# Second attention: first keys ahead of the maxima, the last queries' low half behind the shift, the output product in two column halves

## The edit

On TensorE the 12 products of the first key tile are issued before the wait for the first queries, and the projections between the maxima move up by one job. On VectorE the low half of the last group's queries is taken behind the shift. The output product fills two banks of PSUM, one for each half of its columns; the first 27 of its 36 steps are done for half 0, then the transposes of the last group, then 27 steps for half 1, then the last 9 for each half. VectorE adds the residual and takes bn_stats of each half by itself, and the last layer starts with the aggregation of both. The fillers ahead of the last layer's first transposes are 21 instead of 17.

```diff
--- before.py
+++ after.py
@@ -1237,7 +1237,7 @@
         self.wsg, self.wsu = (sb(n, [P, I], F32) for n in ("wsg", "wsu"))
         self.wsd, self.norm_w = (pool16(2 * D).bitcast(F32) for n in range(2))
         self.wmax, self.wscale, self.winv = (sb(n, [P, self.NI], F32) for n in ("wmax", "wscale", "winv"))
-        self.rows = sb("rows", [self.NI, P], F32)
+        self.rows, self.stats = sb("rows", [self.NI, P], F32), sb("stats", [P, 2, 6], F32)
         self.given = norm_w
         self.scale_dram = nc.dram_tensor("f1_scales", (self.NI, P), F32, kind="Internal").ap()
 
@@ -1249,7 +1249,7 @@
         self.s_pad, self.s_step, self.s_wq, self.s_wq1 = (sem(n) for n in ("pad", "scale_step", "wq", "wq_second"))
         self.s_turned, self.s_placed, self.s_flip, self.s_flipped, self.s_scales = (
             sem(n) for n in ("turned", "placed", "flip", "flipped", "scales"))
-        self.steps = 0
+        self.s_stats, self.steps = sem("stats"), 0
 
     def raw_of(self, g):
         G = self.groups[g]
@@ -1660,9 +1660,10 @@
                     queries(0)
                 if 2 <= k < 2 + L.NKT:
                     keys(k - 2)
-                if k >= 7 and (k - 7) % 3 == 0:
+                if k in (7, 10):
                     queries(1 + (k - 7) // 3)
             shift(0)
+            queries(G - 1)
             for t in range(TT):
                 values(t)
             for e in range(NE):
@@ -1673,9 +1674,12 @@
                 take([turn for turn in plan[e - 1] if turn[0] == "A"])
                 side.on_dve(dve, e)
             take(closing)
-            dve.wait_ge(s_y, 1)
-            dve.scalar_tensor_tensor(x_sb[:, 0, :], psum[:, 0, :], 1.0 / L.so, x_sb[:, 0, :], ALU.mult,
-                                     ALU.add).then_inc(s_done, 1)
+            for h in range(2):
+                cols = x_sb[:, 0, h * D // 2:(h + 1) * D // 2]
+                dve.wait_ge(s_y, h + 1)
+                dve.scalar_tensor_tensor(cols, psum[:, h, 0:D // 2], 1.0 / L.so, cols, ALU.mult, ALU.add).then_inc(s_done, 1)
+                dve.wait_ge(s_done, h + 1)
+                dve.bn_stats(side.stats[:, h, :], cols).then_inc(side.s_stats, 1)
 
         @block.tensor
         def _(pe):
@@ -1780,21 +1784,23 @@
             query_ops = [(g, m, o) for g in range(G) for m in range(QPER) for o in range(len(OPS))]
             each = QPER * len(OPS)
             queries(query_ops[:each])
-            pe.wait_ge(s_qhi, 1)
 
             key_ops = [(m, o) for m in range(L.NKT) for o in range(len(OPS))]
             rest, per = query_ops[each:], len(OPS)
+            keys(key_ops[:per])
+            pe.wait_ge(s_qhi, 1)
             pe.wait_ge(late.s_low, len(late.tiles))
-            spread = L.NKT + len(rest) // per
+            spread = L.NKT - 1 + len(rest) // per
             for k, turn in enumerate(opening[:JOBS]):
                 if k == OF_CONTEXT:
 
                     pe.wait_ge(s_klo, L.NKT)
                 take_turn(turn)
-                if k < L.NKT:
-                    keys(key_ops[k * per:(k + 1) * per])
+                if k < L.NKT - 1:
+                    keys(key_ops[(k + 1) * per:(k + 2) * per])
                 elif k < spread:
-                    queries(rest[(k - L.NKT) * per:(k - L.NKT + 1) * per])
+                    at = (k - L.NKT + 1) * per
+                    queries(rest[at:at + per])
                 else:
                     values(0, OPS[len(OPS) * (k - spread) // (JOBS - spread):len(OPS) * (k + 1 - spread) // (JOBS - spread)])
             values(1, OPS)
@@ -1826,20 +1832,22 @@
 
             ops = [(c, wp, xp) for c in range(CO) for wp, xp in PASSES]
 
-            def project(a0, b0):
+            def project(h, a0, b0):
                 for o in range(a0, b0):
                     c, wp, xp = ops[o]
                     if xp == 0 and wp == 0 and c % QPER == 0:
                         pe.wait_ge(s_alo, c // QPER + 1)
-                    ins = pe.matmul(psum[:, 0, :], aT[:, xp, c, :], woT[:, wp, c, :], start=o == 0,
-                                    stop=o == len(ops) - 1)
+                    ins = pe.matmul(psum[:, h, 0:D // 2], aT[:, xp, c, :], woT[:, wp, c, h * D // 2:(h + 1) * D // 2],
+                                    start=o == 0, stop=o == len(ops) - 1)
                 return ins
 
             pe.wait_ge(s_wo, CO)
             known = len(ops) * (G - 1) // G
-            project(0, known // 2)
+            project(0, 0, known)
             take_turn(closing[1])
-            project(known // 2, len(ops)).then_inc(s_y, 1)
+            project(1, 0, known)
+            for h in range(2):
+                project(h, known, len(ops)).then_inc(s_y, 1)
             side.done(pe)
 
 
@@ -1861,7 +1869,6 @@
         xqT = sb("xqT", [P, DC, P], F16)
         hqT = sb("hqT", [P, IT, P], F16)
         res = sb("res", [P, D], F32)
-        stats = sb("stats", [P, 6], F32)
         mv = sb("mv", [P, 2], F32)
         hpart, warm = sb("hpart", [P, len(ICH)], F32), sb("warm", [P, 1], F32)
         names = ("var", "std", "norm", "ymax", "yn", "xs", "xinv", "xratio", "xs127", "hmax", "hs", "hinv", "hratio")
@@ -1872,7 +1879,7 @@
         whole = lambda bank: psum[:, bank, :].bitcast(I16)
         low = lambda ap: ap.bitcast(F16)[:, 0::2]
         XT, UP, HT, Y = 6, 3, 1, (0, 7)
-        UNUSED, AHEAD = 7, (17, 16)
+        UNUSED, AHEAD = 7, (21, 16)
 
         s_out, s_pad, s_step = sem("out"), sem("pad"), sem("step")
         s_var, s_std, s_xq, s_xT, s_xTc = (sem(n) for n in ("var", "std", "xq", "xT", "xTc"))
@@ -1893,7 +1900,7 @@
 
         @block.gpsimd
         def _(pool):
-            pool.wait_ge(s_before, 1)
+            pool.wait_ge(s_before, 2)
             pool.memset(hid[:, I:IP], ROUND).then_inc(s_pad, 1)
             for n in range(ON_POOL):
                 pool.wait_ge(s_up, n + 1)
@@ -1934,10 +1941,9 @@
                 dve.wait_ge(s_step, steps[0])
 
 
-            dve.wait_ge(s_before, 1)
             dve.wait_ge(w.s_scales, 80)
-            step(dve.bn_stats(stats[:, :], x_sb[:, 0, :]))
-            step(dve.bn_aggr(mv[:, :], stats[:, :]))
+            dve.wait_ge(w.s_stats, 2)
+            step(dve.bn_aggr(mv[:, :], w.stats[:, :, :]))
             dve.tensor_scalar(var, mv[:, 1:2], 1.0 + EPS, EPS * LN_EPS, ALU.mult, ALU.add).then_inc(s_var, 1)
             step(dve.scalar_tensor_tensor(y[:, :], x_sb[:, 0, :], mv[:, 0:1], w.norm_w[:, :], ALU.subtract, ALU.mult))
             step(dve.tensor_reduce(ymax, y[:, :], AX, ALU.max, apply_absolute_value=True))
```

## The computation

```python
x = x + _L0_xattn_ref(_layernorm(x), ctx_4096, ...)     # 32 heads of 16, 1601 keys
x = x + _L0_ffn_ref(_layernorm(x), ...)                 # routed, low rank
x = x + _L1_xattn_ref(_layernorm(x), ctx_4096, ...)     # the second attention
x = x + _L1_ffn_ref(_layernorm(x), ...)                 # int8 feed-forward

def _L1_xattn_ref(latents, context, Wq, Wk, Wv, Wo):    # 16 heads of 96 in 4 groups, D = 512
    hidden = concatenate([context, latents], axis=1)    # 1601 + 256 keys
    q, k, v = latents @ Wq.T, hidden @ Wk.T, hidden @ Wv.T
    attn = softmax(q k^T / sqrt(96))
    return (attn @ v) @ Wo.T

def _L1_ffn_ref(hidden_states, rmsnorm_weight, Wg, Wu, Wd):
    x = rmsnorm(x) * rmsnorm_weight
    q, s = _quant_act(x)                                # per row: max|x| / 127, rounded
    h = silu(q @ Wgq.T * s * wsg) * (q @ Wuq.T * s * wsu)
    q2, s2 = _quant_act(h)
    return q2 @ Wdq.T * s2 * wsd
```

## Where the time went without the edit

| what | us |
|---|---|
| times | 411.23, 412.77 (median), 454.0 |
| profiled execution, its own time | 410.72 |
| span of its slowest core (core 6) | 408.9 |
| spans of the 8 cores | 406.6 to 408.9 |
| TensorE / VectorE / ScalarE / GpSimd busy in that span | 93% / 71% / 63% / 54% |
| mean granted clock, core 6 | 0.991 |
| mean granted clock, all cores | 0.991 to 1.000 |

### Profiler output for the unedited kernel

One profiled execution on the slowest core, in us unless ns is written; L12 is line 12 of the kernel. 1 busy time (PEld: TensorE's weight loads), 2 busy tenths in 40 slices (PEclk: granted clock), 3 DMA queues, 4 the chain that ended last, 5 costly groups with the idle time before them and its releaser, 6 DMA issues.

```text
span 408.9 us, 8226 instructions; the slowest of 8 cores (406.6 to 408.9 us)
## 1 busy us (share of the span) xinstructions
PE 379.1 (93%) x3317; PEld 190.9 (47%) x3317; DVE 289.1 (71%) x460; ACT 256.9 (63%) x390; POOL 222.3 (54%) x261
## 2 busy tenths in 40 slices
PE   5889989999999999999999999899979999999985
PEld 2444723233333333333335556764656666666433
DVE  3779687978797878784015646698978999950454
ACT  2754257876777777768763232536877897998232
POOL 4025034976966577654131385545667888888020
PEclk9998999999999999999999999999999999999989
DMA  7986761011120111210001125410232333201600
GB/s 189 314 169 158 108 187 52 2 52 53 33 72 24 30 53 54 57 46 2 2 3 51 53 73 160 156 28 2 69 94 74 112 99 109 73 0 28 166 0 26
DMA packets 15793, 31.01 MB, mean 76 GB/s; under 512 B 2095, under 2 KB 5449, under 8 KB 15721
## 3 DMA queue, kind: packets, MB, share of 16 engines
q1 hardware_dynamic: 15755, 30.48, 27.0%
HBM read 28.86 MB, written 1.62 MB: 75 GB/s over the span
## 4 chain that ended last, share of the span: by engine, by line
PE 56%; DVE 16%; ACT 15%; DMA 8%; issue 4%; SPq 1%; DVEq 0%; ACTq 0%
PE a_ps L790 10%; ACT a_p L496 8%; PE a_ps L807 7%; PE a_ps L749 5%; PE a_ps L776 5%; DMA a_v<-in_wq 5%; DVE a_mpart L1617 5%; PE a_ps L1759 5%; DMA hT<-in_norm_w 3%; PE a_ps L1775 3%; PE a_ps L831 3%; PE a_ps L811 2%; PE f_ps L1148 2%; PE f_ps L1999 2%; DVE f_wmax L1307 1%
## 5 line engine op out<-in xcount | busy, mean ns | idle before, releaser
L584 DVE TENSOR_REDUCE a_mpart<-a_ps 128x2 f32<-128x1024 f32 x96 | 113.7, 1220 | 18.9 <-PE a_ps L749 17.7
L496 ACT ACTIVATE a_p<-a_ps 128x1024 f32<-128x1024 f32 (+1 forms) x104 | 104.7, 1022 | 32.5 <-PE a_ps L776 30.8
L1477 POOL TENSOR_TENSOR loan<-loan 128x512 f16<-128x512 f32 (+1 forms) x60 | 71.4, 1202 | 25.6 <-ACT loan L1562 25.0
L790 PE MATMUL a_ps<-a_p,a_v 128*32 128x256 f32 (+1 forms) x832 | 66.2, 391 | 0.2 <-ACT a_p L496 0.2
L1759 PE MATMUL a_ps<-a_q,a_k 98*128 98x512 f16 (+1 forms) x180 | 48.9, 379 | 0.2
L1617 DVE TENSOR_REDUCE a_mpart<-a_ps 128x1 f32<-128x512 f32 (+1 forms) x64 | 38.5, 634 | 9.3 <-PE a_ps L1736 8.7
L1561 ACT ACTIVATE loan<-a_ps 128x512 f32<-128x512 f32 (+1 forms) x60 | 36.6, 610 | 12.3 <-PE a_ps L1759 11.6
L1775 PEld LDWEIGHTS a_ps<-a_v,loan 128*128 128x128 f16 (+1 forms) x480 | 36.6, 96 | 15.2 <-ACT a_wo L1551 2.0
L776 PE MATMUL a_ps<-a_q,a_k 64*128 64x512 f16 (+1 forms) x208 | 40.7, 388 | 0.9 <-ACT a_p L496 0.8
L1775 PE MATMUL a_ps<-a_v,loan 128*128 128x194 f16 (+1 forms) x480 | 40.4, 227 | 1.1 <-ACT a_wo L1551 0.6
L749 PE MATMUL a_ps<-a_k,a_q 64*128 64x512 f16 (+1 forms) x224 | 33.8, 334 | 4.2 <-ACT a_p L496 3.2
(11 more groups left out here) (250 smaller groups left out, 619.2 us busy)
## 6 DMA issues: line engine op xcount, KB each, us to landing
a_k<-in_ctxT SPq DMA_DIRECT2D x4, 800.5 KB, 13.5
a_aT<-in_wq SPq DMA_DIRECT2D x12, 256.0 KB, 2.7
a_stage<-in_wo SPq DMA_DIRECT2D x12, 256.0 KB, 2.7
f_raw<-in_Wd SPq DMA_DIRECT2D x4, 688.0 KB, 7.4
f_raw<-in_Wg SPq DMA_DIRECT2D x5, 512.0 KB, 3.6
f_raw<-in_Wu SPq DMA_DIRECT2D x5, 512.0 KB, 3.9
a_v<-in_wq SPq DMA_DIRECT2D x2, 512.0 KB, 13.1
a_v<-in_wo SPq DMA_DIRECT2D x1, 1024.0 KB, 7.1
```

The source lines that it names most:

```text
L496: act.activation(p_buf[0:n, e % NP, :, :], psum[0:n, bank:bank + 2, :], ACT.Exp, scale=float(HD) ** -0.5).then_inc(s_exp, 1)
L584: ins = dve.tensor_reduce(parts[:, :, m], psum[:, bank:bank + 2, 0:ln], AX, ALU.max)
L790: ins = pe.matmul(oT[row:row + VW, :], v_all[0:n, t, s * NG + g, :], p_buf[0:n, e % NP, s, r * QL:(r + 1) * QL], start=t == 0, stop=t == T ...
L1477: pool.tensor_tensor(p16[0:n, buf, 1, :], p32[0:n, buf, :], p16[0:n, buf, 0, :], ALU.subtract).then_inc(s_plo, 1)
```

## Measured

Change in run time: -0.42%.

| what | before | after |
|---|---|---|
| median time, 8 runs each | 411.02 us | 409.06 us |
| ratio after / before, 95% interval | | 0.9958 [0.9941, 0.9974] |
| profiled execution, its own time | 410.72 us | 409.86 us |
| span of its slowest core | 408.9 us (core 6) | 408.1 us (core 3) |
| spans of its 8 cores | 406.6 to 408.9 us | 403.5 to 408.1 us |

The kernel became faster by 0.4%, some 1.7 us by the ratio. The ratios and mean spans leave out the few executions in which the chip was in a slower state (424 to 456 us), while the medians are of all runs. So the stretches are compared, core by core.

The account below looks back on a forecast made before the run. Chains around TensorE were taken to bound the kernel where the change acts. For the slowest core 0.3 + 0.65 - 0.3 and some 0.3 of the clock gave about 1 us of 412: 411.0 us, range 409.4 to 413.0.

Parts of the forecast that it names:

- That the clock would give the slowest core little: End of the kernel: two cores only 0.6 us shorter already show full clock and set the time; some 0.3 us gained.
- That longer filling would keep the clock: Ahead of the last layer's transposes: longer filling should avoid the 1.7 us lost on a core where TensorE idled 1.28 us.
- That the 21 fillers would eat 0.3 us: Ahead of the last layer's transposes: 21 fillers at 0.216 us end near 389.6 us and may cost 0.3 us.
- The halved product and statistics: Output product: half the addition and statistics moves beneath the other half's products, so aggregation starts 0.65 us earlier.
- the end as a whole: Output product to last layer: 0.65 us gained by the halves, less 0.3 us that the fillers may eat.
- The doubled weight loads: Output product, strongest way to a slower time: 36 more loads of about 0.09 us, unhidden, add 3.2 us, giving 414.5 us.
- The opening: Start of the second attention: early first keys and the last queries' low half moved behind the shift gain some 0.3 us.

## Looking back

### Why the prediction was partly wrong

Forecast was a gain of about 1 us, to 411.0 us (409.4 to 413.0). Measured were 409.06 against 411.02 us, a ratio of 0.9958 [0.9941, 0.9974]. The direction was right. The time came out 1.9 us below the forecast, under its range, for two reasons of about the same size: the gain was 1.7 us by the ratio and not 1, and the level was too high, since 412 us was taken for the kernel before from its first times (411.2 and 412.8) and eight runs put it at 411.02.

**The main cause of the gain** is that TensorE keeps its full clock at the start of the last layer, because it idles less ahead of it. Before, TensorE ran out of fillers and idled 1.12 us or more until the last layer's quantized input was ready, and then 0.69 us between the transposes and the first products. On five of eight cores the granted clock then fell from 1.00 to 0.50 (2.4 to 1.2 GHz), and the first 24 products took 6.5 us instead of 4.82: 1.7 us lost. The halved product brings that input 0.34 us earlier (13.06 to 12.72 us from the first output product to the transposes), and its fillers begin 8.18 us behind the first output product, where it was 8.11; with the same 17 fillers that leaves 0.68 us idle, and no core lost its clock there. With the halved product alone the mean span of a core fell by 1.20 us, of which the stretch itself gives 0.34 and the rest, 0.86, agrees with the 0.9 us less that a core lost by its clock. With 15 fillers in the changed kernel the 1.12 us of idle time came back, and so did the loss: on three of eight cores of the profiled execution, and over nine executions 2.3 us per core lost by the clock in the whole kernel, where the kernel before lost 2.1 to 2.2 and the changed kernel with 17 fillers 1.4. The Trainium skill, page "TensorE: Matmul & The Clock Gate", section "What's actually happening", says that the gate follows how busy the array has been recently and knows the two levels. The trace agrees: full clock through the fillers, and on five cores 0.50 behind the stretch that was mostly idle.

**That the clock would give the slowest core little** was the step that failed: the term was put at 0.3 us and measured 1.2. With only the four fillers added to the kernel before, which leaves the opening and the way to the transposes as they were (24.52 and 13.06 us), the time of the slowest core fell to 0.9971 [0.9954, 0.9988] of what it was, 1.2 us (0.5 to 1.9), and the mean span of a core by 1.00 us. The small term was argued from one profiled execution, in which two cores at a full clock at the end were only 0.6 us shorter than the slowest and would therefore set the time. But who keeps the clock is not a property of the core: with the same code ahead of it, cores 2, 3 and 7 kept it in the profiled execution of the kernel before, and cores 1, 3 and 4 in that where only the opening had been changed. So the loss falls on other cores from one execution to the next, and one execution doesn't tell what it costs the slowest. With 0.28 for the opening, 0.34 for the halved product and 1.2 for the clock the sum is 1.8 us, beside the 1.7 measured.

**That longer filling would keep the clock** was right as a mechanism, but the change doesn't owe its clock to it. 21 fillers in the kernel before hold the clock on all eight cores. In the changed kernel they are redundant: with 17 it took 0.9945 [0.9921, 0.9970] of the time before, with 21 0.9958, and the intervals overlap widely.

**That the 21 fillers would eat 0.3 us** of the shorter way was wrong. Each takes 0.216 us, as forecast, but they ended just as the input came: the transposes began 0.56 us behind the start of VectorE's last pass over that input, and 0.54 with 17 fillers. They cost 0.02 us. For a product of 512 columns by itself the Trainium skill, page "TensorE: Matmul & The Clock Gate", section "Back-to-back issue gap", works out about 216 ns to the next one, and the trace agrees; beside it it gives 131 ns as measured in a sustained stream, which these fillers don't reach.

**The halved product and statistics** were put at 0.65 us and brought 0.34 on most cores, and 0.49 against core 6, on which the forecast rested. On six cores of the kernel before VectorE didn't wait for the scales' transfer, and the way was 13.06 us and not core 6's 13.21. The products, too, took a little more, 27 of them 3.11 us (0.115 each instead of the 0.11 forecast), the second half's addition begins 0.08 us later than the whole one did, and the aggregation of two parts takes 0.21 us instead of 0.18. That the end as a whole met its forecast (0.65 less 0.3, beside 0.34 measured) is luck: the halves brought less and the fillers cost almost nothing. The doubled weight loads stayed hidden: all products of the output took 8.18 us instead of 8.11, and not the 3.2 us more that 36 further loads of 0.09 us would have cost.

**The opening** was forecast at 0.3 us and brought 0.28, for the reason given: TensorE wasn't free earlier. The shift was ready 1.49 us before TensorE took it up, since TensorE still had 15 value products and five fillers to issue. Of the 1.48 us that VectorE saved before the shift, little reached the end.

### What to carry to other kernels

Fillers should reach close to the moment when the next operand is ready. How far they fall short is read in the bracket ahead of the next TensorE instruction: here 0.68 us cost nothing and 1.12 us cost 1.7 us on about half of the cores. When a chain beside TensorE is made shorter, ask whether it also closes such a gap, for that can be worth more than the chain. With eight cores look at each one's clock in the stretch, and don't conclude from the core that happened to be slowest in one execution.

### What the runs showed of the hardware that was not expected

The clock is also lost by single cores in the first 60 us, and the cores differ there by more than at the end. Stretch of 0 to 60 us after, cores 2, 3 and 5 in this order:

```profile
0.00:60.00 60.00, 51.26 (x426) 27.61 (x426) 45.09 (x57) 30.37 (x47) 16.83 (x33) 1.00 0.77 193
...
0.00:60.00 60.00, 48.13 (x388) 26.91 (x390) 41.29 (x54) 27.31 (x43) 16.38 (x31) 0.97 0.71 191
...
0.00:60.00 60.00, 51.98 (x434) 28.25 (x434) 45.73 (x58) 30.94 (x47) 17.16 (x34) 1.00 0.79 200
```

The three cores with 1.00 here (2, 5 and 6) began the second attention at 251.2 to 251.8 us and ended at 403.5 to 404.0. The five with 0.97 (0, 1, 3, 4 and 7) began it at 254.4 to 255.8 us and ended at 406.7 to 408.1. The clock can't have cost them all of that (0.03 of 60 us is 1.8). Much of the rest was there before it fell. Cores 3 and 5, the same activation on each, which waits for a transfer, and then core 3's stretch of 30 to 50 us:

```profile
26.64 1.06 ACT L392 ACTIVATE a_wo<-a_v 128x1024 f16<-128x1024 f32 x1 [0.86 <-DMA a_v<-in_wq]
...
23.57 1.06 ACT L392 ACTIVATE a_wo<-a_v 128x1024 f16<-128x1024 f32 x1 [1.40 <-DMA a_v<-in_wq]
...
30.00:50.00 20.00, 19.12 (x210) 12.54 (x211) 16.98 (x20) 7.34 (x12) 7.76 (x5) 0.91 0.59 144
```

This activation begins at 23.6 to 24.1 us on the three cores and at 25.9 to 26.7 on the five, and on four of the five the clock reads 1.00 until 30 us. In front of it ScalarE waits on each core for the transfers of the inputs, 5.6 us in all for the context on core 3 and 2.7 on core 5. That the late transfers also bring on the loss of the clock is not shown.

Equal idle time doesn't give an equal outcome: with 1.12 us ahead of the transposes and 0.69 us behind them, core 0 of the kernel before lost its clock while cores 2 and 3 kept it, and core 7 kept it with 1.40 us. Nor does the fall come at a fixed distance: at the first product behind the transposes on core 6, 1.0 us after it on core 0. What tells these cores apart was not found out; what the idle time moved here is how many cores lose the clock, and not how much one of them loses.
